# A graph-network kernel: feed-forward tail one step later, three reordered engine queues, one bias sum moved, narrower powers

### What does this kernel compute?

```
x = layernorm(x + L0(x, src, dst, edge_attr))          # and three more layers behind it
def L0(x, ...):
    xn   = layernorm(x) * g1 + b1
    msg  = relu(xn[src] + edge_attr)
    aggr = segment_sum(msg, dst)
    h    = relu(((1 + eps) * xn + aggr) @ Wg1 + bg1) @ Wg2 + bg2
    x    = x + h
    xn2  = layernorm(x) * g2 + b2
    return x + gelu(xn2 @ Wf1 + bf1) @ Wf2 + bf2       # Wf1 128x512, Wf2 512x128
```

### What was edited?

The product with Wf2 (`mm4`) and the sum behind it move from lag 3 to a new lag 4 (`tail`); the transposes of the second norm (`pT2`, `n2`) move from lag 2 to lag 3. On TensorE and ScalarE the parts of a step stand in a new order, with `mm4` and `mm3` each in two halves. On VectorE the sum `ma` of a forward unit comes first in the step, the sum `ub` with its statistics comes before the variances, the statistics of the next step's rows (`first_stats`) are taken at the end of a step, and the sum of `x` and `bf2` moves here from GpSimd. The second power and the bias behind it take 12 columns only where a unit starts in the next step, otherwise 8 (node steps) or 4. The count of steps stays.

```
         self.turn = stage(1, NG)
         self.mid = stage(2, M)
         self.ffn = stage(3, M)
+        self.tail = stage(4, M)
         self.out = stage(5, M)
         self.add = s - 6 - NG if 0 <= s - 6 - NG < EG else None
         self.put = s - 7 - NG if 0 <= s - 7 - NG < EG else None
         self.side = lambda lag: UNIT_AT.get(s - lag)
+        self.width = 12 if s + 1 in UNIT_AT else 8 if s < NG else 4
 
 
 class Group:
...
                     pool.wait_ge(x_loaded[m % 3], 16 * (m // 3 + 1))
                     ge(pool, x1_made, m - 1)
                     POOL.tensor_tensor(xb_ring[m % 2], xin3[m % 3], bcast(bg2r), ALU.add).then_inc(xb_made, 1)
-                    ge(pool, s_made, m - 1)
-                    POOL.tensor_tensor(xc_ring[m % 2], xin3[m % 3], bcast(bf2r), ALU.add).then_inc(xc_made, 1)
 
                 for ahead in (3, 2):
                     u = UNIT_AT.get(s + ahead)
...
                     ge(pool, xA_made, s - 5 - NG)
                     last = [u for u in range(UNITS) if unit_start(u) <= s - 1]
                     ge(pool, xhe_made, len(last))
-                    inverse_root(rn[:, s % 2, 0, 0:12], vv[:, 0:12]).then_inc(powc, 1)
+                    inverse_root(rn[:, s % 2, 0, 0:q.width], vv[:, 0:q.width]).then_inc(powc, 1)
                 if s < ET // 2:
                     map_scatter(2 * s)
                     map_scatter(2 * s + 1)
...
             pe.wait_ge(setup_dve, SETUP_DVE)
 
             def step(q):
-                mi, ba = q.mid, q.ffn
+                mi, ba, ta = q.mid, q.ffn, q.tail
 
                 def mm3(c):
                     if c == 0:
...
                     ge(pe, gelu_made, 4 * ba + c - 1)
                     pe.matmul(pm3[c % 2][:], Wf1[:, c * P:(c + 1) * P], f(w["n2"][:]), start=True,
                               stop=True).then_inc(mm3_done, 1)
+
+                def mm4(c):
+                    pe.wait_ge(gelu_made, 4 * ta + c + 1)
+                    for r in range(R):
+                        mm = pe.matmul(pm4[:, r * D:(r + 1) * D], gT[:, c, r * P:(r + 1) * P], Wf2[:, c, :],
+                                       start=(c == 0 and r == 0), stop=(c == 3), skip_group_check=True)
+                    return mm
 
                 if mi is not None:
                     if mi < NG:
...
                         h = HT[:, edge_of(mi) * G:(edge_of(mi) + 1) * G]
                     ge(pe, r_made, mi)
                     pe.matmul(pm1[:], Wg1[:], h, start=True, stop=True).then_inc(mm1_done, 1)
-                if ba is not None:
-                    mm3(0)
-                    mm3(1)
+                if ta is not None:
+                    ge(pe, u_made, ta)
+                    mm4(0)
+                    mm4(1)
                 if mi is not None:
                     pe.wait_ge(r_made, mi + 1)
                     ge(pe, x1_made, mi)
                     rows_times(pm2, w["r"], Wg2[:]).then_inc(mm2_done, 1)
                 if ba is not None:
-                    mm3(2)
-                    mm3(3)
+                    pe.wait_ge(xh2_made, ba + 1)
+                    ge(pe, n2_made, ba)
+                    transposes(pT2, lambda r: w["xh2"][:, r, :]).then_inc(t2_done, 1)
+                if ta is not None:
+                    mm4(2)
+                    mm4(3).then_inc(mm4_done, 1)
+                if ba is not None:
+                    mm3(0)
+                    mm3(1)
                 if q.turn is not None:
                     pe.wait_ge(xh1_made, q.turn + 1)
                     ge(pe, h_made, q.turn)
                     transposes(pT1, lambda r: w["xh1"][:, r, :]).then_inc(t1_done, 1)
-                if ba is not None:
-                    ge(pe, u_made, ba)
-                    for c in range(4):
-
-                        pe.wait_ge(gelu_made, 4 * ba + c + 1)
-                        for r in range(R):
-                            mm = pe.matmul(pm4[:, r * D:(r + 1) * D], gT[:, c, r * P:(r + 1) * P], Wf2[:, c, :],
-                                           start=(c == 0 and r == 0), stop=(c == 3), skip_group_check=True)
-                    mm.then_inc(mm4_done, 1)
-                if mi is not None:
-                    pe.wait_ge(xh2_made, mi + 1)
-                    ge(pe, n2_made, mi)
-                    transposes(pT2, lambda r: w["xh2"][:, r, :]).then_inc(t2_done, 1)
                 u = q.side(0)
                 if u is not None:
                     pe.wait_ge(xhe_made, u + 1)
...
                     pe.wait_ge(attr_loaded[u % 2], 16 * (u // 2 + (1 if u < EG - 1 else 4)))
                     pe.wait_ge(ms_made, u + 1)
                     transposes(pG, lambda r: at[:, u % 2, r, :]).then_inc(ta_done, 1)
+                if ba is not None:
+                    mm3(2)
+                    mm3(3)
 
                 if q.add is not None:
                     k = q.add
...
                         last = A.activation(w["xh1"][:, r, :], x[:, r, :], ACT.Identity,
                                             scale=rn[:, b, 0, 4 + r:5 + r], bias=rn[:, b, 1, 4 + r:5 + r])
                     last.then_inc(xh1_made, 1)
-                gelu(0)
-                gelu(1)
-                u = q.side(3)
-                if u is not None and u < EG:
-                    act.wait_ge(ma_made, u + 1)
-                    ge(act, sum_made, u)
-                    A.activation(f(w["msg"][:]), f(w["ma"][:]), ACT.Relu).then_inc(msg_made, 1)
-                u = q.side(1)
-                if u is not None and u < EG:
-                    act.wait_ge(te_done, u + 1)
-                    ge(act, ma_made, u)
-                    A.activation(f(w["ms"][:]), pG[:], ACT.Identity, bias=col["b1"], scale=col["g1"]).then_inc(ms_made, 1)
-                if ou is not None and ou < NG:
-                    act.wait_ge(ynm_made, s)
-                    ge(act, y_stored[ou % 2], 16 * (ou // 2))
-                    y_rows([0])
-                gelu(2)
-                if ou is not None and ou < NG:
-                    y_rows([1])
-                gelu(3)
-                if q.turn is not None:
-                    act.wait_ge(t1_done, q.turn + 1)
-                    ge(act, mm1_done, q.turn)
-                    A.activation(f(w["h"][:]), pT1[:], ACT.Identity, bias=b1s, scale=g1s).then_inc(h_made, 1)
+                if ba is not None:
+                    act.wait_ge(t2_done, ba + 1)
+                    ge(act, mm3_done, 4 * ba)
+                    A.activation(f(w["n2"][:]), pT2[:], ACT.Identity, bias=col["b2"], scale=col["g2"]).then_inc(n2_made, 1)
                 u = q.side(0)
                 if u is not None:
                     act.wait_ge(nm_made, s)
...
                         last = A.activation(w["xhs"][:, r, :], rows, ACT.Identity, scale=rn[:, b, 0, 8 + r:9 + r],
                                             bias=rn[:, b, 1, 8 + r:9 + r])
                     last.then_inc(xhe_made, 1)
+                u = q.side(1)
+                if u is not None and u < EG:
+                    act.wait_ge(te_done, u + 1)
+                    ge(act, ma_made, u)
+                    A.activation(f(w["ms"][:]), pG[:], ACT.Identity, bias=col["b1"], scale=col["g1"]).then_inc(ms_made, 1)
+                if ou is not None and ou < NG:
+                    act.wait_ge(ynm_made, s)
+                    ge(act, y_stored[ou % 2], 16 * (ou // 2))
+                    y_rows([0, 1])
+                gelu(0)
+                gelu(1)
+                if q.turn is not None:
+                    act.wait_ge(t1_done, q.turn + 1)
+                    ge(act, mm1_done, q.turn)
+                    A.activation(f(w["h"][:]), pT1[:], ACT.Identity, bias=b1s, scale=g1s).then_inc(h_made, 1)
+                if ou is not None and ou < NG:
+                    y_rows([2, 3])
+                u = q.side(3)
+                if u is not None and u < EG:
+                    act.wait_ge(ma_made, u + 1)
+                    ge(act, sum_made, u)
+                    A.activation(f(w["msg"][:]), f(w["ma"][:]), ACT.Relu).then_inc(msg_made, 1)
+                gelu(2)
+                gelu(3)
                 if ou is not None and ou >= NG:
                     act.wait_ge(nm_made, s)
                     b = (s - 1) % 2
...
                         last = A.activation(X[:, R * edge_of(ou) + r, :], ub[:, ou % 2, r, :], ACT.Identity,
                                             scale=rn[:, b, 0, r:r + 1], bias=rn[:, b, 1, r:r + 1])
                     last.then_inc(xA_made, 1)
-                if ou is not None and ou < NG:
-                    y_rows([2, 3])
-                if mi is not None:
-                    act.wait_ge(t2_done, mi + 1)
-                    ge(act, mm3_done, 4 * mi)
-                    A.activation(f(w["n2"][:]), pT2[:], ACT.Identity, bias=col["b2"], scale=col["g2"]).then_inc(n2_made, 1)
 
             for s in range(STEPS + 2):
                 step(Step(s))
...
```

(48 more changed lines are left out.)

### What does the profiler show before the change?

How to read it: one execution, slowest core, us unless ns; L and a number is a source line. 1 busy time by engine, 2 the same in 40 slices (tenths; PEclk the granted TensorE clock), 3 DMA queues, 4 the chain that set the end, 5 groups by cost and what they waited for, 6 DMA issues and landing times. The chain is left out here.

```text
span 2757.7 us, 46205 instructions
## 1 busy us (share of the span) xinstructions
PE 2262.2 (82%) x12335; PEld 1596.7 (58%) x12335; DVE 2127.2 (77%) x7999; ACT 1771.4 (64%) x3624; POOL 2110.6 (77%) x1659
## 2 busy tenths in 40 slices
PE   2999999999999999988882366665899999587784
PEld 1766776676676666766662355542566766344442
DVE  3777777777777777888873489967899999488886
ACT  2788888877777777644441377763699999433331
POOL 5999999989999999577884287758868883467775
PEclk9999999999999999999995588887999999788886
DMA  3533332221222221123335766635556665201110
GB/s 70 97 104 104 110 106 82 81 72 58 60 64 62 63 64 51 36 37 45 39 41 133 231 200 203 194 97 142 169 194 220 222 219 182 74 25 35 36 37 23
DMA packets 289687, 281.61 MB, mean 102 GB/s; under 512 B 52606, under 2 KB 201454, under 8 KB 289449
## 3 DMA queue, kind: packets, MB, share of 16 engines
q1 hardware_dynamic: 246249, 234.17, 27.5%
q0 software_dynamic: 43200, 44.70, 8.6%
HBM read 137.89 MB, written 142.34 MB: 102 GB/s over the span
## 5 line engine op out<-in xcount | busy, mean ns | idle before, releaser
L621 POOL TENSOR_TENSOR rn<-chv,mhalf 128x4 f32<-128x4 f32 (+2 forms) x368 | 739.1, 2018 | 239.7 <-DVE chv L1654 85.6
L874 PE MATMUL pm<-Wf,gT 128*128 128x128 f32 x3936 | 459.5, 275 | 0.0
L874 PEld LDWEIGHTS pm<-Wf,gT 128*128 128x128 f32 x3936 | 451.3, 192 | 12.9 <-issue 12.9
L842 PE MATMUL pm3a<-w_n,Wf 128*128 128x512 f32 x492 | 265.1, 621 | 20.7 <-ACT gT L1048 20.5
L1127 ACT ACTIVATE w_n<-pT,cols 128x512 f32<-128x512 f32 x123 | 95.6, 777 | 245.0 <-PE pT L807 245.0
L842 PE MATMUL pm3b<-w_n,Wf 128*128 128x512 f32 x492 | 251.4, 592 | 0.0
L807 PE MATMUL pT<-ident,w_xh 128*128 128x128 f32 x1032 | 166.4, 285 | 96.5 <-DVE w_xh L1390 46.6
L807 PEld LDWEIGHTS pT<-ident,w_xh 128*128 128x128 f32 x1032 | 118.8, 143 | 178.9 <-DVE w_xh L1390 73.5
L1048 ACT ACTIVATE gT<-pm3a,bf1c 128x512 f32<-128x512 f32 x246 | 167.3, 680 | 52.1 <-PE pm3a L842 52.1
L1052 ACT ACTIVATE oB<-ub,ynm 128x128 f32<-128x128 f32 x392 | 181.1, 488 | 0.0
L1384 DVE SCALAR_TENSOR_TENSOR rn<-chs,rn 128x4 f32<-128x4 f32 x127 | 22.3, 175 | 201.8 <-POOL rn L621 201.8
(11 more groups left out here) (340 smaller groups left out, 6325.4 us busy)
## 6 DMA issues: line engine op xcount, KB each, us to landing
table_y<-oB SPq DMA_DIRECT2D x97, 256.0 KB, 2.0
xin<-in_x_dram SPq DMA_DIRECT2D x66, 256.0 KB, 2.7
table_c<-oA SPq DMA_DIRECT2D x65, 256.0 KB
out_dram<-s2b SPq DMA_DIRECT2D x65, 256.0 KB
table_y<-X SPq DMA_DIRECT2D x51, 256.0 KB, 4.1
gT<-table_y SPq DMA_DIRECT2D x38, 256.0 KB, 4.3
xin<-table_b SPq DMA_DIRECT2D x34, 256.0 KB, 3.2
table_b<-s2b SPq DMA_DIRECT2D x33, 256.0 KB
```

The costliest lines, as they stand in the source:

```text
L621: return POOL.tensor_tensor(out, in_, mhalf[:, 0:in_.shape[-1]], ALU.pow)
L842: pe.matmul(pm3[c % 2][:], Wf1[:, c * P:(c + 1) * P], f(w["n2"][:]), start=True, stop=True).then_inc(mm3_done, 1)
L874: mm = pe.matmul(pm4[:, r * D:(r + 1) * D], gT[:, c, r * P:(r + 1) * P], Wf2[:, c, :], start=(c == 0 and r == 0), stop=(c == 3), skip_grou ...
```

### What were the times without the change?

| | us |
|---|---|
| time, median of 3 runs (lowest, highest) | 2759.38 (2757.16, 2762.8) |
| the profiled execution: its own time | 2760.25 |
| the profiled execution: span | 2757.7 |
| TensorE matmuls busy, whole span | 2262.2 (82%) |
| VectorE busy, whole span | 2127.2 (77%) |
| ScalarE busy, whole span | 1771.4 (64%) |
| GpSimd busy, whole span | 2110.6 (77%) |
| mean granted TensorE clock (1 is full) | 0.919 |

### Did it help?

Change in run time: -3.9%.

The kernel took 2652.02 us (median of 4 runs, 2650.29 to 2652.5) where the kernel before took 2758.27 us (2755.9 to 2762.8) beside it: ratio 0.9612, 95% interval 0.9595 to 0.9628.

What follows compares the result with a forecast made beforehand. It took TensorE to bound the node steps and VectorE the edge steps; 22 us (node) + 17 (edge) + 3 (last steps) = 42 us less gave 2717 us, between 2692 and 2746.

Steps and rivals of the forecast that it cites:

- In the node steps TensorE sets the pace: Node steps: TensorE, busy 193.29 of 200 us, is the limit; its 3.4% idle time is latency, about 36 us.
- nearly as full: Node steps: GpSimd is busy 182.32 of 200 us, the rest mostly gaps between DMA issues; no separate gain given.
- I count on 22 us of it: Node steps: of about 36 us of TensorE idle time, 22 us are expected to be gained.
- the cut for a VectorE and ScalarE loop: Node steps: the loop through norms and both queues is about two TensorE steps long, so 22 of 36 us count.
- the strongest way to a slower kernel: Node steps: VectorE's longer queue delays norm factors, 98 steps grow 0.35 us each, 2774 us; slower by over 0.2%: 0.10.
- The edge steps: About 21 steps, VectorE-paced: the second power falls from 2.27 to 1.41 us, cutting its second GpSimd wait, 17 us.
- The last steps: Last steps, where the powers follow each other alone: the narrower second power saves 3 us more.

Runs made afterwards that it cites:

- all eight kernels: The kernel before with every combination of moved sum, new order and narrower second power, from none to all three: 0 to 106.3 us less than the kernel before.

### Why was the prediction wrong?

The direction was right. The gain of the node steps was forecast at 22 us and measured at 78.0 us, or 86.6 us with the first three steps of the pipeline. These 64.6 us are the miss; the edge steps gave some 5 us more than was forecast and the last stretch some 5 us less, and these two cancel.

**The main cause of the 106 us.** In the 98 node steps the time of a step was, near enough, the longer of two queues. GpSimd's queue held 10.8 us of work and DMA issue gaps a step, with 7.8 us of waits for another engine in 800 us. TensorE's queue in the old order held 10.4 us in backward and 10.6 us in forward steps, on average: in a backward step without a unit's transposes 9.63 us of dense matmuls and 0.55 us of hand-overs to ScalarE and back, 10.18 us. Moving the sum alone took the first limit away (43.7 us less, steps of 10.61 and 10.39 us); the new order alone took away the second, behind the first (17.0 us less); both together made 82.0 us, 21 more than their sum, with steps of 10.22 and 9.98 us in which TensorE is idle for less than 0.03 us. In the old order, with the sum moved, a still lighter GpSimd (the narrow power) changed no node step: 10.61 and 10.39 us again. The order was tried as one piece, so which of its moved parts pays is not shown. The edge steps are the third part: with the sum and the order changed but 12 columns kept they stay at 13.03 us, with the narrow power they take 11.98 us.

**"In the node steps TensorE sets the pace", with 3.4% idle, about 36 us, of which 22 were counted: the step that failed.** It took the busy share, 193.29 of 200 us, as work. It isn't: matmuls are pipelined, and in this profile one that is not followed at once shows its whole drain as busy. The same matmuls show 2262.2 us before and 2218.0 us after. By the distance of starts the loss was 0.84 us in a step of 10.47 (9.63 for the same matmuls after the change), 8% and not 3.4%, and the node steps really gave 78.0 us (37.0 and 41.0), besides 8.6 in the first three. The Trainium skill, Perfetto Trace Analysis, section Identifying the Most-Contended Engine, calls the busy share of matmuls a poor measure of how close a kernel is to its limit, because they are pipelined; by this the forecast's base was wrong from the start, and the traces agree, with 44 us of busy time gone and no matmul fewer. Nor did TensorE alone set the pace: with only its order mended the kernel gained 17.0 us.

**GpSimd "nearly as full", the rest "mostly gaps between its DMA issues": seen, and not used.** 182.32 us busy in 200 and the issue gaps make a full queue, and a full queue sets the pace. The prediction named the sum and the columns that GpSimd loses and gave them no time of their own. Moving the sum alone, in the old kernel, gave 43.7 us; with the whole change but the sum back on GpSimd, 50.7 of the 106.3 us were left (2710.32 us).

**"I count on 22 us of it": the cut for a VectorE and ScalarE loop was not needed.** The prediction feared that VectorE's longer queue would delay the norm factors and, through ScalarE's queue, the products with Wf2. The wait is there: from 200 to 1000 us ScalarE waits 78.9 us in total for the norm factors, the longest wait of the kernel after. But TensorE reads the result half a step later and hardly waits for it (799 of 800 us busy). So the strongest way to a slower kernel, 0.35 us more a step, did not come about either.

**The edge steps: 17 us forecast, 21.5 measured; the path was right, the term partly luck.** The prediction took 0.86 us off VectorE's second wait for GpSimd, as the difference between a power of 12 columns, 2.27 us, and one of 4, 1.41 us. But that 1.41 us belongs to a first power, which starts after a wait. A second power of 4 columns, directly behind the first, took 1.12 us on average in the edge steps, so the power got 1.15 us shorter, and the wait of 0.93 us went as a whole. In the old order the narrow power alone gave 0.82 us a step (13.06 to 12.24), 16.5 us over 20 steps; with the new order it gave 1.05 us (13.03 to 11.98). The waits do not make the difference: VectorE's waits for GpSimd fell from 1.87 to 0.93 us a step in the old order and from 1.81 to 0.93 in the new. VectorE's own work does: its comparisons of the second layer's rows (`xin<-at,src_f`) took 1.11 instead of 0.91 us a step with the narrow power in the old order, and 0.97 instead of 1.08 in the new. Why they did stays open.

**The last steps: 3 us less forecast, not seen.** What lies behind the last of the edge steps is 2.2 us longer in the profile of after. With the narrow power alone that stretch was 5 us shorter and with the new order alone 6 us longer, so the drain of a pipeline that ends one step later may have cost what the powers gave. Later stages vary by some us too, and this stays open.

### What carries over to other kernels?

Measure the pace of a pipelined TensorE by the distance between the starts of the same matmul in two steps, and its floor by the distance where nothing waits; the busy share hides stalls. For an engine that issues DMAs, add its issue gaps to its busy time before calling it less than full. Where two queues are nearly equally long, moving work off one and tightening the other are worth less apart than together (here 43.7 and 17.0 us against 82.0), so size them as the larger of two limits and not as two gains.

### What did the runs show of the hardware?

GpSimd's gather can be held by a scan on VectorE. With the narrow power alone a gather that started 0.53 us into a scan of 1.28 us took 1.59 us and ended 0.84 us behind the scan's end. In 22 of its backward steps the gather started so, and took 1.52 to 1.59 us. In the kernel before the gather in this place started about 0.12 us before the scan's end and took 1.03 us. So some 0.55 of the 0.63 us that the powers had given in such a step were lost again, and backward steps stayed at 10.80 us. The Trainium skill, SBUF — State Buffer, section Who interferes with whom, says that a VectorE instruction with two inputs in SBUF contends with a GpSimd instruction that reads SBUF, and that the order of issue decides which of them is blocked. The trace agrees for the scan, which has two SBUF inputs, and the gather, which reads its indices there. It does not show the reverse: VectorE's sum `s2b` of two SBUF tiles took 0.68 us where nothing ran on GpSimd at its start (303 times in the node steps of all eight kernels) and as long where a gather was running (455 times).

GpSimd's powers are longer beside VectorE's sums too, and that took back part of what the moved sum gave. Over the first pipeline of all eight kernels a power of 12 columns took 2.27 us where no VectorE instruction ran at its start (456 of them), and 2.74 us on average, up to 2.97, where it started inside the sum of `x` and `bf2`, which adds two SBUF tiles on VectorE (134 of them). A power of 4 columns took 1.07 us where nothing ran, 1.05 inside VectorE's statistics, which read one tile, and 1.39 inside its sum of two tiles, `s2b`. In the old order the moved sum did not reach the second power (2.26 us with it, 2.27 without, in forward steps), as it ran during the first. In the new order, with 12 columns, the second power of forward steps took 2.85 us with the sum on VectorE and 2.28 us with it on GpSimd, so GpSimd's busy time fell from 9.80 to 9.18 us a step, by half of the sum's 1.3 us. TensorE had become the limit by then, so this cost no time here.

The power on GpSimd costs by the column: the second power of an edge step took 2.27 us with 12 columns and 1.12 with 4. The 8 unused columns were 1.15 us of GpSimd's time, of which VectorE had waited for 0.93.
